# Two-layer adapter kernel: the head builds its tables differently

### What is the reference?

```python
# x: (128, 32, 512); subjects, slots: 128 indices each
def layer0(x, subjects, weights, biases):           # weights (32, 32, 32), biases (32, 1, 32)
    w, b = weights[subjects], biases[subjects]
    return jnp.einsum('bct,bcd->bdt', x, w) + jnp.transpose(b, (0, 2, 1))

def layer1(x, slots, W, b, lora_As, lora_Bs):       # W (512, 512), As (32, 512, 16), Bs (32, 16, 512)
    base_out = jnp.einsum('bti,oi->bto', x, W) + b
    lora_h = jnp.einsum('bti,bir->btr', x, lora_As[slots])
    return base_out + jnp.einsum('btr,bro->bto', lora_h, lora_Bs[slots]) * 2.0

x = x + layer0(x, itok_B_0_31, weights, biases)
out = x + layer1(x, itok_B_0_23, W, b, lora_As, lora_Bs)
```

### What was edited?

w0 is loaded four times, into the four groups of 32 partitions where it is used, with no spread through TensorE. The first two tiles' blocks are made by VectorE, which adds the identity in the same step; for the others the identity is added to the whole table once, later. b0 and b1 are spread by GpSimd's `partition_broadcast`. The table of A in two parts is gone: for each tile ScalarE copies the high part of four slots from `a_raw` into `w_cat`, and GpSimd subtracts for the low part. The loads are dealt out anew between the two queues, the two index lists come in one load, GpSimd adds the identity to W behind b0's broadcast and one tile's bias, and the first tile's first half waits chunk by chunk for the low part of W.

```diff
+        def a_place(part, t, j):
+
+            at = a_at[t % 2] + RANK * j
+            return w_cat[:, part, :, at:at + RANK]
+
+        def a_of(slot):
+            return a_raw[:, bass.ds(slot, 1), :].rearrange("p a (k r) -> p (a k) r", k=CHUNKS)
+
+        def block_place(t, j):
+            rows = slice(ROWS * j, ROWS * (j + 1))
+            return w_blk[t % 2][rows, rows].rearrange("p (a d) -> p a d", a=1)
+
+        def block_of(subject, j):
+            return s_all[ROWS * j:ROWS * (j + 1), bass.ds(subject, 1), :]
...
-            sp.dma_start(s_raw[:], w0).then_inc(s_in, 16)
-            sp.dma_start(index[:, 0, :], subj.rearrange("(a n) -> a n", a=1)).then_inc(subj_in, 16)
-            for k in range(CHUNKS):
+            sp.dma_start(index[:], indices.rearrange("(a w) n -> a w n", a=1)).then_inc(index_in, 16)
+            for j in range(PER_TILE):
+                sp.dma_start(s_all[ROWS * j:ROWS * (j + 1), :, :].rearrange("p s d -> p (s d)"), w0).then_inc(s_in, 16)
+            for k in (0, 2):
                 sp.dma_start(w_raw[:, k, :], w1[k]).then_inc(w_in[k], 16)
-            sp.dma_start(index[:, 1, :], slot.rearrange("(a n) -> a n", a=1)).then_inc(slot_in, 16)
+            sp.dma_start(x_raw[1][:], x_tiles[1]).then_inc(x_in[1], 16)
             for n in range(PARTS):
                 sp.dma_start(a_raw[:, slots_of(n, PARTS), :],
...
-            def place_a(t):
+            def lo_of_a(t):
                 slots = four_of(1, t, mybir.EngineType.Pool)
-                if t >= 2:
-                    pool.wait_ge(h_done, t - 1)
+                pool.wait_ge(a_hi_done, t + 1)
                 for j in range(PER_TILE):
-                    at = a_at[t % 2] + RANK * j
-                    last = pool.tensor_copy(
-                        w_cat[:, :, :, at:at + RANK],
-                        a_all[:, bass.ds(slots[j], 1), :, :].rearrange("p a h (k r) -> p (a h) k r", k=CHUNKS))
-                last.then_inc(a_done, 1)
+                    last = pool.tensor_tensor(a_place(1, t, j), a_of(slots[j]), a_place(0, t, j).bitcast(fp32),
+                                              ALU.subtract)
+                last.then_inc(a_lo_done, 1)
...
-            pool.wait_ge(subj_in, 16)
-            pool.wait_ge(b0_done, 2)
+            pool.wait_ge(b0_in, 16)
+            pool.partition_broadcast(b0_all[:].rearrange("p s d -> p (s d)"), b0_row[:]).then_inc(b0_done, 1)
+            pool.wait_ge(index_in, 16)
+            pool.wait_ge(b0_done, 1)
             place_b0(0)
-            place_b0(1)
             for k in range(CHUNKS):
                 diagonal = w_raw[:, k, P * k:P * (k + 1)]
                 pool.wait_ge(w_in[k], 16)
                 pool.tensor_tensor(diagonal, diagonal, ident[:], ALU.add).then_inc(w_summed, 1)
+            place_b0(1)
             pool.wait_ge(row_of_done, 1)
-            for t in range(BS - 1):
-                gather_b(t)
-            for n in range(2):
-                slots = slots_of(n, PARTS)
-                pool.wait_ge(a_hi_done, n + 1)
-                pool.tensor_tensor(a_all[:, slots, 1, :], a_raw[:, slots, :], a_all[:, slots, 0, :].bitcast(fp32),
-                                   ALU.subtract).then_inc(a_lo_done[0], 1)
-            pool.wait_ge(slot_in, 16)
-            pool.wait_ge(a_hi_done, PARTS)
-            pool.wait_ge(a_lo_done[0], 2)
-            pool.wait_ge(a_lo_done[1], 2)
-            place_a(0)
+            gather_b(0)
+            lo_of_a(0)
+            pool.wait_ge(b1_in, 16)
+            pool.partition_broadcast(bias1[:], b1_row[:]).then_inc(b1_done, 1)
+            gather_b(1)
             place_b0(2)
-            place_a(1)
+            lo_of_a(1)
+            gather_b(2)
 
             for t in range(TILES):
                 if t + 3 < TILES:
                     gather_b(t + 3)
                     place_b0(t + 3)
                 if t + 2 < TILES:
-                    place_a(t + 2)
+                    lo_of_a(t + 2)
 
         @block.scalar
         def _(act):
+            act.dma_start(b0_row[:], b0.rearrange("s a d -> a (s d)")).then_inc(b0_in, 16)
             act.dma_start(x_raw[0][:], x_tiles[0]).then_inc(x_in[0], 16)
-            act.dma_start(b0_row[:], b0.rearrange("s a d -> a (s d)")).then_inc(b0_in, 16)
-            act.dma_start(x_raw[1][:], x_tiles[1]).then_inc(x_in[1], 16)
-            act.dma_start(b1_row[:], b1.rearrange("(a n) -> a n", a=1)).then_inc(b1_in, 16)
+            for k in (1, 3):
+                act.dma_start(w_raw[:, k, :], w1[k]).then_inc(w_in[k], 16)
+            act.wait_ge(ones_done, 1)
+            act.copy(spare[0:1, :], ones[:, 0:1])
             for j in range(PER_TILE):
                 act.dma_start(slot_of[ROWS * j:ROWS * (j + 1), :],
                               slot_by_tile[j:j + 1, :].to_broadcast([ROWS, TILES])).then_inc(slot_of_in, 16)
-            act.wait_ge(ones_done, 1)
-            act.copy(spare[0:1, :], ones[:, 0:1])
+            act.dma_start(b1_row[:], b1.rearrange("(a n) -> a n", a=1)).then_inc(b1_in, 16)
...
             def place_w(t):
                 subjects = four_of(0, t, mybir.EngineType.Activation)
+                act.wait_ge(x2t_made, t - 1)
+                for j in range(PER_TILE):
+                    last = act.copy(block_place(t, j), block_of(subjects[j], j))
+                last.then_inc(blk_done, 1)
+
+            def hi_of_a(t):
+                slots = four_of(1, t, mybir.EngineType.Activation)
                 if t >= 2:
-                    act.wait_ge(x2t_made, t - 1)
+                    act.wait_ge(h_done, t - 1)
                 for j in range(PER_TILE):
-                    rows = slice(ROWS * j, ROWS * (j + 1))
-                    last = act.copy(w_blk[t % 2][rows, rows].rearrange("p (a d) -> p a d", a=1),
-                                    s_all[rows, bass.ds(subjects[j], 1), :])
-                last.then_inc(blk_done, 1)
+                    last = act.copy(a_place(0, t, j), a_of(slots[j]))
+                last.then_inc(a_hi_done, 1)
 
             def hi_of_w(k):
                 act.wait_ge(w_summed, k + 1)
                 act.copy(w_halves(0, k), w_raw[:, k, :].rearrange("p (a b) -> p a b", a=2)).then_inc(w_hi_done, 1)
 
-            def hi_of_a(n):
-                act.wait_ge(a_in[n], 16)
-                act.copy(a_all[:, slots_of(n, PARTS), 0, :], a_raw[:, slots_of(n, PARTS), :]).then_inc(a_hi_done, 1)
-
-            act.wait_ge(b0_spread, 1)
-            act.copy(b0_all[:, slots_of(0, 2), :].rearrange("p s d -> p (s d)"), b0_ps[0]).then_inc(b0_done, 1)
-            act.wait_ge(subj_in, 16)
-            act.wait_ge(blocks_zeroed, 1)
-            act.wait_ge(s_done, 2)
-            place_w(0)
-            place_w(1)
             for k in range(CHUNKS):
                 hi_of_w(k)
+            act.wait_ge(index_in, 16)
+            for n in range(PARTS):
+                act.wait_ge(a_in[n], 16)
             hi_of_x2t(0)
             hi_of_a(0)
-            hi_of_a(1)
-            act.wait_ge(b1_spread, 1)
-            act.copy(bias1[:], b1_ps[:]).then_inc(b1_done, 1)
-            hi_of_a(2)
-            hi_of_a(3)
             hi_of_x2t(1)
-            place_w(2)
             act.wait_ge(lo_rows_done, 1)
             mid_of_b(0)
+            hi_of_a(1)
+            act.wait_ge(s_done, 1)
+            place_w(2)
...
+                if left >= 2:
+                    hi_of_a(t + 2)
...
+            def place_first_w(t):
+                subjects = four_of(0, t, mybir.EngineType.DVE)
+                for j in range(PER_TILE):
+                    rows = slice(ROWS * j, ROWS * (j + 1))
+                    last = dve.tensor_tensor(block_place(t, j), block_of(subjects[j], j), eye4[rows, :, :], ALU.add)
+                last.then_inc(blk_done, 1)
+
+            dve.wait_ge(index_in, 16)
+            dve.wait_ge(blocks_zeroed, 1)
             dve.wait_ge(eye_done, 1)
-            for n in range(2):
-                dve.wait_ge(s_spread, n + 1)
-                dve.tensor_tensor(s_all[:, slots_of(n, 2), :], s_ps[n].rearrange("p (s d) -> p s d", s=SLOTS // 2),
-                                  eye4[:].to_broadcast([P, SLOTS // 2, ROWS]), ALU.add).then_inc(s_done, 1)
-            dve.wait_ge(b0_spread, 2)
-            dve.wait_ge(b0_done, 1)
-            dve.tensor_copy(b0_all[:, slots_of(1, 2), :].rearrange("p s d -> p (s d)"), b0_ps[1]).then_inc(b0_done, 1)
+            dve.wait_ge(s_in, 16 * PER_TILE)
+            place_first_w(0)
+            place_first_w(1)
             dve.wait_ge(slot_of_in, 16 * PER_TILE)
             dve.wait_ge(rank_done, 1)
             dve.tensor_scalar(b_row_of[:], slot_of[:], float(RANK), rank_f[:, 0:1], ALU.mult, ALU.add).then_inc(row_of_done, 1)
...
             lo_of_w(0)
+            sum_x2t(0)
             lo_of_w(1)
-            sum_x2t(0)
             lo_of_w(2)
             lo_of_w(3)
+            lo_of_x2t(0)
             sum_x2t(1)
-            lo_of_x2t(0)
-            for n in range(2, 4):
```

(54 more changed lines are left out.)

### What did one profiled run look like?

The page is one execution under the profiler, slowest core; times in us unless marked ns, Lnnn a source line. Parts: engine busy times, 40 slices in busy tenths (PEclk is TensorE's granted clock), DMA queues, the critical chain, the costliest instruction groups (busy, mean ns, idle before and its releaser), DMA issues.

```text
span 179.1 us, 4022 instructions
## 1 busy us (share of the span) xinstructions
PE 164.3 (92%) x1194; PEld 157.5 (88%) x1194; DVE 111.3 (62%) x247; ACT 82.7 (46%) x236; POOL 117.9 (66%) x301
## 2 busy tenths in 40 slices
PE   0997429999999999999999999999999999999992
PEld 0436429899999999999999999999999999999992
DVE  3315962666666767676666667666666666666662
ACT  0255940555555555544444444544455545553300
POOL 1019868677778888777777777777777777772200
PEclk9999999999999999999999999999999999999999
DMA  6992502345554555465655555555555555332121
GB/s 174 301 365 72 140 36 62 118 145 167 163 162 157 167 172 178 167 179 176 178 176 176 181 176 173 175 167 161 168 172 167 174 175 167 92 105 98 43 95 59
DMA packets 13341, 27.67 MB, mean 154 GB/s; under 512 B 1892, under 2 KB 2150, under 8 KB 13320
## 3 DMA queue, kind: packets, MB, share of 16 engines
q1 hardware_dynamic: 10276, 18.49, 31.1%
q0 software_dynamic: 2560, 8.39, 17.1%
q10 hardware_dynamic: 484, 0.55, 0.9%
HBM read 19.03 MB, written 8.39 MB: 153 GB/s over the span
## 4 chain that ended last, share of the span: by engine, by line
PE 87%; DVE 4%; ACT 2%; DMA 2%; issue 1%; POOL 1%; POOLq 1%; DVEq 0%
PE out_ps L423 66%; PE x2t_ps L423 15%; PE out_ps L438 2%; PE ht_ps L480 2%; PE out_ps L443 2%; DMA s_raw<-in_w 2%; DVE a_all L388 2%; ACT a_all L284 1%; DVE w_cat L355 1%; POOLq L134 1%; POOL bias L191 1%; POOL w_cat L201 0%; DVE b_all L348 0%; ACT w_cat L280 0%; ACT x2t_hi L260 0%
## 5 line engine op out<-in xcount | busy, mean ns | idle before, releaser
L423 PE MATMUL out_ps<-w_cat,x2t_hi 128*128 128x256 f32 (+1 forms) x512 | 94.6, 305 | 6.7 <-DVE x2t_lo L369 3.5
L423 PEld LDWEIGHTS out_ps<-w_cat,x2t_hi 128*128 128x128 f32 x512 | 79.0, 193 | 7.3 <-issue 7.3
L201 POOL CAST w_cat<-a_all 128x128 fp32r x128 | 46.0, 398 | 31.1 <-PE out_ps L423 29.0
L423 PE MATMUL out_ps<-w_cat,x2t_lo 128*128 128x256 f32 (+1 forms) x256 | 61.1, 300 | 0.0
L209 POOL DMA_INDIRECT b_raw<-in_lora_b,b_row_of x32 | 45.4, 1420 | 5.5 <-DVE x2t L364 4.3
L423 PEld LDWEIGHTS out_ps<-w_cat,x2t_lo 128*128 128x128 f32 x256 | 45.4, 193 | 0.0
L423 PE MATMUL x2t_ps<-w_blk,x_raw 128*128 128x128 f32 x256 | 36.2, 289 | 0.0
L314 ACT CAST ht_hi<-ht_ps 128x128 fp32r<-128x128 f32 x32 | 8.5, 266 | 59.4 <-PE ht_ps L480 59.4
L423 PEld LDWEIGHTS x2t_ps<-w_blk,x_raw 128*128 128x128 f32 x256 | 34.5, 204 | 1.5 <-ACT w_blk L274 1.5
L399 DVE TENSOR_TENSOR h_m<-out_ps,h_mask 128x128 f32<-128x128 f32 x32 | 9.4, 292 | 35.8 <-PE out_ps L423 35.8
L191 POOL COPY bias<-b_all 128x32 f32 x128 | 21.1, 209 | 11.7 <-DVE b_all L348 11.4
(11 more groups left out here) (39 smaller groups left out, 69.0 us busy)
## 6 DMA issues: line engine op xcount, KB each, us to landing
out<-out_sb SPq DMA_DIRECT2D x31, 256.0 KB, 2.7
x_raw<-in_x SPq DMA_DIRECT2D x30, 256.0 KB, 3.6
w_raw<-in_w SPq DMA_DIRECT2D x4, 256.0 KB, 5.5
a_raw<-in_lora_a SPq DMA_DIRECT2D x4, 256.0 KB, 6.5
x_raw<-in_x ACTq DMA_DIRECT2D x2, 256.0 KB, 3.9
b_raw<-in_lora_b,b_row_of POOLq DMA_INDIRECT x32, 3.9
out<-out_sb SPq DMA_DIRECT2D x2, 128.0 KB, 1.8
s_raw<-in_w SPq DMA_DIRECT2D x1, 128.0 KB, 3.4
```

The source lines that it names most:

```text
L201: last = pool.tensor_copy(w_cat[:, :, :, at:at + RANK], a_all[:, bass.ds(slots[j], 1), :, :].rearrange("p a h (k r) -> p (a h) k r", k=CHU ...
L423: return pe.matmul(out_, left, right, start=start, stop=stop, skip_group_check=True)
```

### How fast was the old version?

| | before |
|---|---|
| time, median of 3 (lowest to highest) | 180.2 us (179.47 to 180.32) |
| the profiled execution: time, span | 180.69 us, 179.1 us |
| busy share of the span: TensorE, VectorE, ScalarE, GpSimd | 92%, 62%, 46%, 66% |
| TensorE busy in 28 to 100 us and in 100 to 170 us | 71.56 of 72.00, 70.00 of 70.00 |
| TensorE busy in 16 to 20, 20 to 24, 24 to 28 us | 0.81, 2.90, 1.54 of 4.00 |
| DMA rate in 8 to 12 us | 361 GB/s |
| mean of one x2t_hi on ScalarE, one x2t_lo on VectorE | 621 ns, 754 ns |

### What happened to the run time?

The kernel now needs 8.7% more time.

The kernel after takes 195.81 us (median of 4 runs, 195.43 to 196.14), the kernel before 180.18 us: the ratio is 1.0875, 95% interval 1.0837 to 1.0914. The change costs 15.6 us.

What follows compares the result with a forecast made beforehand. TensorE bounds the steady tiles, so the head decides: 9 us less there, weighed about three to one against a gain of 5 with a slow b0 broadcast, gives 8 us off: 172.0 us, range 169.0 to 176.5.

Steps and rivals of the forecast that it cites:

- the steady tiles stay bound by TensorE: Past the head: TensorE is busy all of 100 to 170 us and the change leaves its work there alone.
- ScalarE's four added copies and GpSimd's subtractions cost nothing there: Steady tiles: ScalarE is only 46% busy, and GpSimd's four casts become subtractions of half the elements; no cost.
- the b0 broadcast is about 2.1 us and stays hidden: Head, GpSimd ahead of W's sums: 1,024 elements take an estimated 2.1 us from about 3.5 us on, hidden.
- The prediction's worse case: Head: b0's broadcast takes some 8 us more, W's sums begin near 14 us, gain 5; weighed about one against three.
- the sum: Head: second half of the first tile at 17.5 instead of 26.46 us, weighed against a slow b0 broadcast: 8 us off.
- the strongest way to slower: Head: the broadcasts together hold GpSimd 20 us, W's sums slip behind them, time 185 us; chance of slower 0.05.
- all else gains 9 us: Head, first tile on TensorE: first half from 14.6 us, second half at 17.5 instead of 26.46 us, 9 us less.
- the wait for A: Head, ScalarE ahead of x2t_hi: all of A landed at 13.2 us, then x2t_hi 0.62 and x2t_lo 0.75 us.
- the prediction's own use of that sentence: Head, GpSimd: a code load of about 6 us ahead of the first call makes the gain nearer 6, about 174 us.

### Why was the prediction wrong?

The main cause of the measured 15.6 us is that GpSimd stands still each time it goes over to `partition_broadcast` and again when it goes back to TENSOR_TENSOR, its two-input additions and subtractions. The change does this twice, to spread b0 and to spread b1, and the four idle times of 8.63, 6.68, 6.33 and 7.55 us hold back the first two tiles: the first two by way of GpSimd's sums of W and the identity, the other two by way of b1 itself, tile 1's gather of B rows and tile 1's part of A. Not all of their 29.2 us count, as W's sums would have had to wait for W's loads until 9.51 us in any case (measured with b0 alone spread by TensorE). A further 2.0 us fall to TensorE, which after its idle time was granted 0.50 of its clock from 40 to 48 us. With both spreads put back on TensorE and all else of the change kept, the kernel took 172.71 us instead of 195.81: the broadcasts cost 23.1 us, and the rest of the change gains 7.4 us on the 180.06 us that the kernel before took beside it.

Point by point:

- That the steady tiles stay bound by TensorE and the change leaves their period alone: held. TensorE is busy 80.00 of 80.00 us from 100 to 180 us after the change; tiles follow each other by 4.66 us in both kernels (37.69 to 42.35 us before, 52.75 to 57.41 us after).
- That ScalarE's four added copies and GpSimd's subtractions cost nothing there: held, by the same period. The subtractions came out at 432 ns each against the casts' 398 ns, so they are no cheaper, but they are hidden.
- That the b0 broadcast is about 2.1 us and stays hidden, or at worst takes 8 us more, so that W's sums begin near 14 us: wrong. The call itself took 1.30 us, but GpSimd stood still 8.63 us before it and 6.68 us after it, and W's sums began at 19.92 us. The prediction's worse case counted one delay of 8 us and no way back. With b0 alone spread by TensorE the sums began at 9.51 us and the time fell by 10.6 us.
- That b1's broadcast has no term in the sum: the step that failed most. It stands between GpSimd's low parts of A for tiles 0 and 1, so GpSimd goes over and back a second time while the first tiles wait for it. The idle times of 6.33 and 7.55 us around it put the second half of tile 1 (the matmuls that take in the tile's A) at 46.08 us, against 33.03 us before. On the way TensorE stood 4.18 us for VectorE, which had to have b1 (there at 34.73 us) ahead of all its work on the tiles; 5.21 us for ScalarE, which waited for the gather issued behind the broadcast; and 3.57 us for the low part of A. With b1 alone spread by TensorE the kernel took 181.4 to 181.6 us, 14.3 us less; with b0's broadcast already gone, it is worth 12.5 us (185.2 against 172.71 us).
- That the strongest way to slower is the broadcasts holding GpSimd for 20 us, so that W's sums slip and the time is 185 us: right that GpSimd is held, wrong in size and for the most part in place. The four idle times add up to 29.2 us, the two calls to 2.1 us, and the time is 195.8 us. W's sums slipped by 5.5 us against the kernel before and the second half of tile 0 by 1.3 us; the rest of the loss lies behind them, with b1.
- That all else gains 9 us, with the first half of tile 0 at 14.6 us and its second half at 17.5 us: right in kind, too large. With both spreads on TensorE these began at 17.41 and 19.41 us, and the gain was 7.4 us. The prediction let the wait for A start x2t_hi at 13.2 us. In that run A's last load landed at 14.3 us, so this term was 1.1 us too small, and x2t's sum released x2t_hi just behind it, at 14.74 us. Two terms were missing: w0, whose four loads kept VectorE's blocks waiting until 10.39 us, with x2t on TensorE from 11.83 us; and 1.0 us in which x2t_lo stood behind VectorE's low parts of W.

That the cost belongs to the change of kind and not to each call is shown by a run with both broadcasts back to back ahead of W's sums: the same two calls, but only one change each way. The second call followed with no idle time and took 0.80 us, and the kernel took 182.65 us, 13.2 us less than with the calls apart. The traces mark the change too: all ten idle times, in the kernel after and in the three runs that kept one broadcast or both, have at their start a pair of MODIFY_POOL_CONFIG records of GpSimd's sequencer, on the line of the instruction that then starts late. There is no such pair ahead of the second of two calls back to back, and with both spreads on TensorE only the pair at the start is left, which the kernel before has as well.

The Trainium skill (GPSIMD Engine Reference, 2.1 Instruction dispatch) says that the first call of a freshly loaded GpSimd kernel pays a load of its code of about 6 us, counted from MODIFY_POOL_CONFIG on, with no instruction of its own in the profile. The idle times here, 5.6 to 8.7 us over all runs and each behind such a record, agree with that in kind; they are paid on the way back as well, and anew for each change. By the prediction's own use of that sentence, as one delay of 6 us, the time would have been 174 us. That GpSimd loads code in the idle time is not shown by any run; the place, the size and the cost of the idle time are.

### What carries over to other kernels?

Before an operation is moved to GpSimd, look at what stands before and after it there: a `partition_broadcast` of 0.8 or 1.3 us ahead of TENSOR_TENSOR instructions cost 12.3 to 15.7 us of the engine's time standing still, there and back, and two apart cost almost twice as much as two together (29.2 against 15.7 us). The sign in a trace is idle time put down to "issue", with MODIFY_POOL_CONFIG on GpSimd's sequencer at its start. If such a call must be used, put all of them side by side at one place where the engine has nothing urgent behind it; a spread through an idle TensorE (3.75 us for b0 in the head here) was cheaper. Look also at which engine waits for its result first: here VectorE waited for b1 ahead of the tiles, though it needed it only for their last step. In a sum, give every moved operation a term of its own, the small one behind the large one as well.

### What was not expected of the hardware?

- PARTITION_BROADCAST itself is quick: 1.30 us for 1,024 fp32 elements to 128 partitions, 0.80 us for 512.
- The way back is charged at the next TENSOR_TENSOR, not at the next instruction: after each broadcast, copies and gathers ran at once, and only the TENSOR_TENSOR behind them stood for 6.7 to 7.6 us. Whether other operations pay as well was not tried.
- The way in took 7.8 to 8.7 us for b0's broadcast, while the first loads ran, and 5.6 and 6.3 us for b1's, with the DMA engines nearly idle. The way back took 6.7 to 7.6 us either way. What makes the way in differ was not tried.
- Not every pair of MODIFY_POOL_CONFIG records costs that much: the one ahead of the making of the identity, in every run, had 0.25 or 0.51 us of idle time at it.
